# One transformer stack on eight cores: the mean taken from the residual add, the norm's factor applied behind the matmuls, a quantizing pass reordered into two halves

## The chip, the cores and the metric

The kernel runs on all 8 cores of one Trainium2 chip. There are four sequences of 256 tokens; each core computes 128 tokens of one of them through the whole network, with all weights read from HBM by itself. No core talks to another. The time of a run is that of its slowest core, in microseconds of the device, and smaller is better.

## The reference

Eight sublayers follow each other, each with a layer norm ahead of it and a residual add behind it:

```
def layernorm(x): return (x - mean(x)) / sqrt(var(x) + 1e-5)
x = x + L0_xattn(layernorm(x), ctx)   # softmax(layernorm(x @ kv @ kv.T / 16) * gamma + beta)
x = x + L0_ffn(layernorm(x))          # 16 experts, top 4, + shared expert times a sigmoid gate
x = x + L1_xattn(layernorm(x), ctx)   # 16 heads, rotary queries and keys, softmax
x = x + L1_ffn(layernorm(x))          # weights to -1, 0, 1, activations to 8 bits, gate, up, down
x = x + L2_xattn(ctx, layernorm(x))   # (1-g) * layernorm(x) + g * A, A from the context alone
x = x + L2_ffn(layernorm(x))          # 8 small experts, top 2
x = x + L3_xattn(layernorm(x), ctx)   # 16 heads, rotary keys
x = x + L3_ffn(layernorm(x))          # as L0_ffn, top 4 made to sum to 1
```

In the fourth, a weight matrix is divided by the mean of its magnitudes, rounded and clipped to -1, 0, 1; the activations of a token are divided by their largest magnitude over 127, plus 1e-5, and rounded. Everything that reads a layer norm through a matmul is linear in it, so the factor 1/sqrt(var + 1e-5) of a token can be applied to a matmul's result as well as to its input.

## The kernel before

Each engine has its own instruction list, written out by hand; semaphores order them. A core holds its 128 tokens as X, one token to a partition, 256 columns. Stage numbers in the code are 0 to 7, one for each sublayer.

**A norm** is `normalize` on VectorE (L780): BatchNorm statistics of X, their aggregate, the variance plus epsilon in `vare`; GpSimd raises it to the power -1/2 into `rstd` (`norms`, L1328); VectorE writes XN = (X - mean) * rstd (L789). TensorE transposes XN in two matmuls (`ln_transposes`, L409), ScalarE copies the result from PSUM to XT (L1082), and the sublayer's first matmuls read XT. While the norm goes on, TensorE runs `keep_clock` (L416), matmuls whose result nobody reads (12, 4, 10 and 14 in the four places' counts, each count halved for the number issued), and the `fuse` steps, products of weights alone for one of the attentions. The steps of the first attention run in stages 0 to 2 (L433 and L444), those of the last in stages 2 to 6 (L440, L444, L451, L455, L461). ScalarE copies each step's result.

**The mixture layers** (stages 1 and 7) go through 7 groups of hidden columns: gate and up matmuls (L537, weights split into a rounded high part by ScalarE, L1113, and the remainder by VectorE and GpSimd, L877, L1307, L1316; one group with whole weights, L515), the gate function on ScalarE, the product with the expert's score on VectorE (L891), four transposes (L547), the down matmuls (L555). Groups are loaded by SyncE into a ring of four slots. The router (`router`, L829) makes the scores from the logits (L502).

**The attentions** (stages 2 and 6) go through 8 pairs of heads in a software pipeline: in stage 2 queries for four heads (`queries`, L589), their latent form (`wide`, L601), the rotary step on VectorE (L942, L943), `narrow` (L615), in stage 6 `narrow` alone (L620); then scores (L632), the row maximum on VectorE (L950), exponentials on ScalarE (L1224), division (L957, L958), transposes (L644), the weighted sum (L654), output (L662). In stage 2 the three matrices of the quantized layer are prepared in passing: ScalarE sums their magnitudes (L1192) for t = 0, 2, 4, TensorE adds the sums over partitions (`weight_sum`, L700), VectorE rounds each matrix in three passes of 2048 columns (L923, L925, L927), at the pairs given by QUANT_AT.

**The quantized layer** (stage 3) finds the largest magnitude of a token, rounds in three steps over two halves of the columns, transposes, and multiplies by the two gate and up matrices in 8 matmuls (L725); VectorE forms the hidden product in two halves (L1022), takes its largest magnitude over 1024 columns (L1025), rounds and goes through the down matrix (L740). Stage 4 adds the normalised X and the context's matrix (L1045); stage 5 is the small experts' layer (L750, L753, L1283, L1060, L758, L760).

## Time and profile before

| | |
|---|---|
| median of 3 runs | 238.2 us (236.68 to 238.87) |
| the profiled execution's own time | 239.25 us |
| its span, slowest core (core 4) | 237.6 us |
| spans of the eight cores | 233.6 to 237.6 us |
| granted TensorE clock, mean over a core's span | 0.964 (core 4) to 0.985 (core 6) |
| busy: TensorE 86%, VectorE 56%, ScalarE 46%, GpSimd 23% | |

The span runs from a core's first instruction to its last; the execution's own time has 1.65 us around it. A busy share is a mean over stages. A row of a timeline gives the start, the duration, the engine with line and operation, what is written and read, and in brackets how long the engine had been idle and who ended the wait. The granted clock is a share of the full 2.4 GHz; its two levels here are 1.0 and 0.5.

### The profile page before, as it was taken

What the parts mean: (1) busy time and instruction counts of PE and PEld (TensorE: products, weight loads), DVE (VectorE), ACT (ScalarE), POOL (GpSimd) and SP (SyncE); (2) the same over time, 40 slices, a digit from 0 to 9 for tenths busy, and PEclk for the clock granted to TensorE, in tenths of its full rate; (3) what the DMA queues carried; (4) which work ended last, traced back from release to release, by engine and by line L of the source; (5) the groups of instructions that cost most, each with busy time, mean ns of one, the idle gap of its engine ahead of it and who ended that gap; (6) DMA issues with size and microseconds to landing.
All of it is one profiled execution on the core that took longest, in us unless ns stands there. A gap on an engine that the chain in (4) does not pass through costs nothing.

```text
span 237.6 us, 4474 instructions; the slowest of 8 cores (233.6 to 237.6 us)
## 1 busy us (share of the span) xinstructions
PE 204.7 (86%) x1320; PEld 148.9 (63%) x1321; DVE 134.2 (56%) x364; ACT 108.7 (46%) x244; POOL 54.2 (23%) x40
## 2 busy tenths in 40 slices
PE   0977996999996997899978876896989898899995
PEld 0544475787885886776645544564656576578884
DVE  2352798659440388888736754222587524956720
ACT  2143819564131644754355656241595505636310
POOL 1012558566000000000000001017061001927400
PEclk9999997999999999999999999687999999999999
DMA  5999999999999999983259320001305000054300
GB/s 96 294 303 315 340 309 332 307 304 323 325 327 339 329 326 321 246 225 68 90 182 316 116 97 1 3 0 19 157 4 178 3 0 1 0 190 166 90 0 22
DMA packets 8615, 41.94 MB, mean 177 GB/s; under 512 B 1104, under 2 KB 1936, under 8 KB 6416
## 3 DMA queue, kind: packets, MB, share of 16 engines
q1 hardware_dynamic: 8592, 41.66, 56.0%
q8 instruction: 11, 0.18, 0.3%
q14 instruction: 12, 0.10, 0.1%
HBM read 41.53 MB, written 0.13 MB: 175 GB/s over the span
## 4 chain that ended last, share of the span: by engine, by line
PE 58%; DVE 12%; DMA 11%; issue 7%; ACT 5%; SPq 3%; POOL 1%; DVEq 1%; ACTq 0%; POOLq 0%
DMA ringGU<-in_w 11%; PE banks L555 11%; PE banks L537 9%; PE banks L416 4%; PE banks L632 4%; PE banks L662 3%; PE banks L589 3%; PE banks L644 3%; PE banks L654 3%; PE banks L547 3%; PE banks L601 3%; PE banks L620 2%; PE banks L615 2%; PE banks L515 1%; PE banks L444 1%
## 5 line engine op out<-in xcount | busy, mean ns | idle before, releaser
L537 PE MATMUL banks<-WGr,XTr 128*128 128x512 f32 x144 | 37.4, 409 | 0.1
L1328 POOL TENSOR_TENSOR rstd<-vare,minus_half 128x1 f32<-128x1 f32 x9 | 4.9, 548 | 130.7 <-DVE vare L784 123.2
L537 PEld LDWEIGHTS banks<-WGr,XTr 128*128 128x128 f32 x144 | 26.9, 188 | 6.7 <-issue 0.9
L1307 POOL TENSOR_TENSOR WGr<-ringGU,WGr 128x1024 fp32r<-128x1024 f32 x12 | 28.6, 2379 | 3.1 <-ACT WGr L1113 2.7
L1113 ACT CAST WGr<-ringGU 128x1024 fp32r<-128x1024 f32 x24 | 24.4, 1048 | 10.3 <-PE banks L537 5.7
L555 PE MATMUL banks<-ringD,WORK 128*128 128x256 f32 x112 | 27.1, 389 | 0.0
L1316 POOL TENSOR_TENSOR WGr<-ringGU,WGr 128x512 fp32r<-128x512 f32 x12 | 18.4, 1536 | 24.4 <-ACT WGr L1113 24.4
L1224 ACT ACTIVATE WORK<-banks,WORK 128x256 f32<-128x256 f32 x32 | 14.9, 473 | 18.4 <-DVE WORK L950 15.2
L555 PEld LDWEIGHTS banks<-ringD,WORK 128*128 128x128 f32 x112 | 21.1, 197 | 2.5
L950 DVE TENSOR_REDUCE WORK<-banks 128x2 f32<-128x512 f32 x16 | 11.1, 691 | 13.6 <-PE banks L632 11.9
L891 DVE SCALAR_TENSOR_TENSOR WORK<-banks,score,WORK 128x176 f32<-128x176 f32 (+12 forms) x46 | 14.5, 373 | 7.3 <-PE banks L537 5.4
L958 DVE TENSOR_SCALAR WORK<-WORK 128x256 f32<-128x256 f32 x32 | 14.0, 439 | 3.8 <-DVE WORK L957 0.5
L416 PE MATMUL banks<-keys 128*128 128x256 f32 x58 | 15.9, 420 | 0.0
L877 DVE TENSOR_TENSOR WGr<-ringGU,WGr 128x512 fp32r<-128x512 f32 x10 | 11.5, 1146 | 4.5 <-ACT WGr L1113 4.5
L632 PE MATMUL banks<-keys,queries 64*128 64x256 f32 x64 | 11.8, 444 | 2.4 <-ACT queries L1216 2.4
L416 PEld LDWEIGHTS banks<-keys 128*128 128x128 f32 x58 | 11.7, 210 | 2.3 <-issue 0.8
L644 PE MATMUL banks<-ident,WORK 128*128 128x128 f32 x64 | 10.1, 280 | 2.7 <-DVE WORK L958 1.6
L1186 ACT COPY WORK<-banks 128x512 f32<-128x512 f32 x14 | 8.2, 585 | 8.7 <-PE banks L547 8.7
L547 PE MATMUL banks<-ident,WORK 128*128 128x128 f32 x56 | 9.1, 287 | 3.2 <-ACT WORK L1186 2.4
L662 PE MATMUL banks<-PF,WORK 128*128 128x256 f32 x32 | 11.1, 429 | 0.1
L547 PEld LDWEIGHTS banks<-ident,WORK 128*128 128x128 f32 x56 | 6.9, 146 | 6.1 <-issue 5.0
L1232 ACT COPY WORK<-banks 128x512 f32<-128x512 f32 x16 | 9.5, 592 | 2.7 <-PE banks L644 2.7
(199 smaller groups left out, 345.7 us busy)
## 6 DMA issues: line engine op xcount, KB each, us to landing
ringGU<-in_w SPq DMA_DIRECT2D x14, 1024.0 KB, 9.3
ringD<-in_w SPq DMA_DIRECT2D x14, 512.0 KB, 10.4
rawB<-in_B SPq DMA_DIRECT2D x4, 960.0 KB, 24.8
rawB<-in_B SPq DMA_DIRECT2D x4, 896.0 KB, 12.4
rawA<-in_A SPq DMA_DIRECT2D x4, 896.0 KB, 12.8
ringGU<-in_w1ffn SPq DMA_DIRECT2D x3, 1024.0 KB, 17.1
rawA<-in_Wq SPq DMA_DIRECT2D x4, 512.0 KB, 9.6
rawA<-in_Kq SPq DMA_DIRECT2D x4, 384.0 KB, 10.7
```

The source lines that it names most:

```text
L416: mm(bank[:, 0:S], keys[:, 0:P], keys[:, :], start=True, stop=True)
L537: last = mm(bank[:, :], XTr[:, x, k, :], WGr[:, m % 2, y, w, k * GW:(k + 1) * GW], start=(k == 0 and x + y == 0), stop=(k == KD - 1 and x ...
L547: last = tr(PB[4][:, q * P:(q + 1) * P], hid[:, n % 2, q * P:(q + 1) * P], ident[:, :])
L555: last = mm(PB[6][:, 0:D], HT[:, n % 2, q * P:(q + 1) * P], ringD[:, ring_slot(f, g), q * D:(q + 1) * D], start=(g == 0 and q == 0), stop= ...
L632: last = mm(score_banks(l, t)[:, e, :], Q2[own, n % 2, :], keys[own, :], start=True, stop=True)
L644: last = tr(PB[7][:, (k * 2 + e) * P:(k * 2 + e + 1) * P], expw(l, t)[:, e, k * P:(k + 1) * P], ident[:, :])
L662: mm(PB[6][:, 0:D], CCT[:, n % 2, :], PF[:, t, :], start=(t == 0), stop=(t == PAIRS - 1)).then_inc(sem("y_done"), 1)
L891: last = v.scalar_tensor_tensor(hid[:, n % 2, lo:hi], PB[2 + n % 2][:, lo:hi], score[:, e:e + 1], sil[:, n % 2, lo:hi], ALU.mult, ALU.mult)
L1113: sc.copy(WGr[:, m % 2, 0, w, :], ringGU[:, ring_slot(f, g), w * KD * GW:(w + 1) * KD * GW]).then_inc(sem(("gate_high", "up_high")[w]), 1)
L1224: sc.activation(expw(l, t)[:, e, :], score_banks(l, t)[:, e, :], ACT.Exp, bias=nmx[:, n % 2, e:e + 1], accum_out=esum[:, n % 2, e:e + 1]). ...
L1307: g_.tensor_tensor(WGr[:, m % 2, 1, 1, :], ringGU[:, ring_slot(f, g), o:2 * o], WGr[:, m % 2, 0, 1, :].bitcast(F32), ALU.subtract)\
L1316: g_.tensor_tensor(WGr[:, m % 2, 1, 0, GW:2 * GW], ringGU[:, ring_slot(f, g), GW:2 * GW], WGr[:, m % 2, 0, 0, GW:2 * GW].bitcast(F32), ALU ...
```

## The change

**The norm.** The residual adds also sum X over its columns (`accum_out=xsum`). `centre` replaces `normalize` ahead of stages 1, 2, 5, 6 and 7: VectorE writes 256 X - sum in two halves, TensorE transposes each half as it comes, VectorE itself copies XT. ScalarE, which no longer copies XT, squares the centred row with its accumulator as `vare` (`squares`), and GpSimd takes its power -1/2. The factor then goes in behind the matmuls: as the `scale` of the exponentials, of the gate functions, of the router's exponentials, into the scores of the experts, and, in the attentions, into the negated maxima through one more ScalarE instruction for a pair (L1274 of the changed kernel). Stage 0 keeps its norm. In stage 4 the subtraction and the add of the matrix go ahead of the wait for `rstd`.

```diff
+            def centre(stage_, scales):
+                c = CENTRED.index(stage_)
+                for k in range(KD):
+                    v.tensor_scalar(XN[:, k * P:(k + 1) * P], X[:, k * P:(k + 1) * P], float(D), xsum, ALU.mult, ALU.subtract).then_inc(sem("centred"), 1)
+                norms[0] += 1
+                dve.wait_ge(sem("centred_T"), c + 1)
+                v.tensor_copy(XT[:, :, :].rearrange("p k s -> p (k s)"), PB[0][:, 0:KD * P]).then_inc(sem("centred_copied"), 1)
+                if scales:
+                    dve.wait_ge(sem("rstd_ready"), norms[0])
+                    v.tensor_scalar(half_rstd, rstd[:, 0:1], 0.5, None, ALU.mult)
+                    v.tensor_scalar(rstd2, rstd[:, 0:1], rstd[:, 0:1], None, ALU.mult)
+                    link(v.tensor_scalar(minus_rstd, rstd[:, 0:1], -1.0, None, ALU.mult))
...
-            def transposed(n):
-                act.wait_ge(sem("ln_T"), n + 1)
-                sc.copy(XT[:, :, :].rearrange("p k s -> p (k s)"), PB[0][:, 0:KD * P]).then_inc(sem("xt_done"), 1)
+            def squares(stage):
+                act.wait_ge(sem("centred"), 2 * CENTRED.index(stage) + 2)
+                sc.activation(twork_row, XN[:, :], ACT.Square, scale=1.0 / 16.0, accum_out=vare[:, :]).then_inc(sem("squared"), 1)
...
+                    sc.activation(nmr[:, n % 2, :], nmx[:, n % 2, :], ACT.Copy, scale=rstd[:, 0:1]).then_inc(sem("bias_ready"), 1)
+                    act.wait_ge(sem("bias_ready"), n + 1)
                     for e in range(2):
-                        sc.activation(expw(l, t)[:, e, :], score_banks(l, t)[:, e, :], ACT.Exp, bias=nmx[:, n % 2, e:e + 1],
+                        sc.activation(expw(l, t)[:, e, :], score_banks(l, t)[:, e, :], ACT.Exp, bias=nmr[:, n % 2, e:e + 1], scale=rstd[:, 0:1],
```

**Fuse steps and fillers.** The last two steps of the first attention leave the loop of stage 2: one goes between the transposes and the first queries, the other behind them. The steps of the last attention are spread anew over stages 3 to 6, and the filler matmuls shrink.

```diff
-WARM_ATTENTION_NORM = (12, 10)
-WARM_DOWN_NORM = 4
-WARM_EXPERTS_HIDDEN = 6
+WARM_ATTENTION_NORM = (4, 0)
+WARM_EXPERTS_HIDDEN = 4
 WARM_FIRST_PAIRS = 4
-WARM_FFN_NORM = 14
-MAGNITUDES_AT = (0, 2, 4)
-SUMS_AT = (1, 3, 5)
-QUANT_AT = ((2, 3, 3), (4, 5, 6), (7, 8, 8))
+WARM_FFN_NORM = 4
+SUMS_AT = (2, 4, 6)
+QUANT_AT = ((3, 4, 5), (6, 7, 8))
...
-        FUSE_DRAIN, FUSE_NORM, FUSE_HIDDEN, FUSE_DOWN, FUSE_EXPERTS, FUSE_QUERIES = range(2), range(2, 7), range(7, 12), range(12, 17), range(17, 19), range(19, 20)
+        FUSE_DRAIN, FUSE_NORM, FUSE_HIDDEN, FUSE_DOWN, FUSE_EXPERTS = range(2), range(2, 6), range(6, 11), range(11, 15), range(15, 18)
+        FUSE_QUERIES, FUSE_LAST = range(18, 19), range(19, 20)
```

**The quantized matrices.** Magnitudes are summed in halves of 1024 columns, one half at each of t = 0 to 5. The third matrix is no longer rounded inside the loop: two passes follow the loop's last division, the third goes into stage 3. The loads of stage 7's first groups wait for one matrix each, not for all three.

**The quantized layer.** The scale is made from the centred row and sqrt(var + eps) (a second power on GpSimd, `std`), so that the normalised row is not written; the gate and up matmuls go by column half (gate 0, up 0, gate 1, up 1), and the hidden product's largest magnitude is taken half by half.

```diff
-                normalize(3, farthest)
-                link(v.tensor_scalar(amax, amax, rstd[:, 0:1], None, ALU.mult))
-                link(v.tensor_scalar(xs, amax, 1.0 / 127.0, 1e-5, ALU.mult, ALU.add))
-                link(v.reciprocal(xr, xs))
-                dve.wait_ge(sem("ln_x"), 4)
+                link(v.tensor_scalar(amax, amax, 1.0 / 127.0, None, ALU.mult))
+                dve.wait_ge(sem("std_ready"), 1)
+                link(v.scalar_tensor_tensor(scaled, std, 1e-5, amax, ALU.mult, ALU.add))
+                link(v.reciprocal(xr, scaled))
...
+                weights_quantized(WQ_ORDER[2], 2)
```

Two places show how the lists move. TensorE at the start of stage 2, before; rawA holds the attention's weights, rawB those of the fuse steps, WORK the queries:

```order
L589 MATMUL banks<-XT,rawA 128x128 x7
L601 MATMUL banks<-WORK,rawA 96x128 [waits qh_copied,rope_read]
L601 MATMUL banks<-WORK,rawA 96x128 x3
L433 MATMUL banks<-rawB 96x64 [waits fuse_copied,b_full3]
L433 MATMUL banks<-rawB 96x64 x7
L444 MATMUL banks<-rawB 64x256 [waits b_full3]
L444 MATMUL banks<-rawB 64x256 x3
L615 MATMUL banks<-WORK,rotated 64x128 [waits rope_read]
L615 MATMUL banks<-WORK,rotated 64x128 x7
L700 MATMUL banks<-wstat,ones 128x1 [waits w_abs,qh_copied,ones_set]
```

And now, somewhat later in the same list:

```order
L630 MATMUL banks<-WORK,rotated 64x128 [waits q_copied,rope_read]
L630 MATMUL banks<-WORK,rotated 64x128 x7
L604 MATMUL banks<-XT,rawA 128x128 [waits a_full2,qh_copied]
L604 MATMUL banks<-XT,rawA 128x128 x7
L714 MATMUL banks<-wstat,ones 128x1 [waits w_abs,qh_copied,ones_set]
L714 MATMUL banks<-wstat,ones 128x1
L647 MATMUL banks<-keys,queries 128x256 [waits q_copied,exp_done]
```

The two fuse steps are gone from between `wide` and `narrow`, and the first sum over partitions, which needs the queries' bank copied, now stands directly behind a `queries` (L604 is what L589 was).

ScalarE between the quantized layer and the small experts, before (MFT, GF, MF are results of fuse steps; the ACTIVATE on minus_half is the one that loads the table of the exponential):

```order
L1102 COPY MFT<-banks 128x512 [waits fuse_done]
L1096 COPY PF<-banks 128x512 [waits fuse_done]
L1104 COPY MF<-banks 128x2x256 [waits fuse_done]
L1121 ACTIVATE small<-minus_half 128x1
L1082 COPY XT<-banks 128x256 [waits ln_T]
L1283 ACTIVATE pr,small<-banks,small 128x8 [waits logits2_max]
```

And now:

```order
L1137 COPY rotated<-banks 128x256 [waits fuse_done]
L1145 COPY MFT<-banks 128x512 [waits fuse_done]
L1164 ACTIVATE small<-minus_half 128x1
L1125 ACTIVATE twork,vare<-XN 128x257 [waits centred]
L1335 ACTIVATE pr,small<-banks,small,rstd 128x8 [waits logits2_max,rstd_ready]
```

The table load stood ahead of the copy of XT and now stands ahead of the squares, and the exponential also waits for the factor that comes out of them.

## Rows read from the trace of the kernel before

**Rows 1.** The timeline of core 4, the norm ahead of stage 2 (columns as above)

```profile
66.60 0.42 DVE L911 SCALAR_TENSOR_TENSOR X<-banks,X 128x256 f32<-128x256 f32 x1 [2.09 <-PE banks L555]
67.13 0.43 DVE L782 BATCH_NORM_STATS2 st<-X 128x6 f32<-128x256 f32 x1
68.91 0.41 DVE L789 TENSOR_SCALAR XN<-X,mv,rstd 128x256 f32<-128x256 f32 x1 [0.80 <-POOL rstd L1328]
69.46 0.41 PE L409 MATMUL banks<-ident,XN 128*128 128x128 f32 x2 [0.39 <-DVE XN L789]
69.96 0.37 ACT L1082 COPY XT<-banks 128x256 f32<-128x256 f32 x1 [4.68 <-PE banks L409]
70.73 2.02 PE L589 MATMUL banks<-XT,rawA 128*128 128x128 f32 x16 [0.86 <-ACT XT L1082]
```

**Rows 2.** The same timeline, early in stage 1

```profile
34.51 1.99 ACT L1113 CAST WGr<-ringGU 128x1024 fp32r<-128x1024 f32 x2 [4.40 <-DMA ringGU<-in_w]
37.13 0.63 PE L547 MATMUL banks<-ident,WORK 128*128 128x128 f32 x4 [1.59 <-ACT WORK L1186]
```

**Rows 3.** The same timeline, TensorE's fuse steps and its waits in stage 2

```profile
73.58 1.09 PE L601 MATMUL banks<-WORK,rawA 128*96 128x128 f32 x8 [0.82 <-ACT WORK L1209]
77.25 0.90 PE L433 MATMUL banks<-rawB 64*96 64x64 f32 x16
78.08 1.08 PE L444 MATMUL banks<-rawB 128*64 128x256 f32 x8
89.56 0.70 PE L632 MATMUL banks<-keys,queries 64*128 64x256 f32 x4 [0.80 <-ACT queries L1216]
93.57 1.69 PE L589 MATMUL banks<-XT,rawA 128*128 128x128 f32 x13 [1.24 <-DVE wstat L916]
119.94 0.63 PE L644 MATMUL banks<-ident,WORK 128*128 128x128 f32 x4 [1.63 <-DVE WORK L958]
```

**Rows 4.** The same timeline, ScalarE and VectorE in stage 2 and at its end

```profile
85.50 0.58 ACT L1209 COPY WORK<-banks 128x512 f32<-128x512 f32 x1 [1.76 <-PE banks L589]
115.55 1.23 DVE L927 TENSOR_SCALAR WBdown<-ringGU 128x2048 bf16<-128x2048 f32 x1
125.12 0.42 DVE L984 TENSOR_TENSOR X<-X,banks 128x256 f32<-128x256 f32 x1 [5.44 <-PE banks L662]
```

**Rows 5.** The same timeline, stages 3 and 4

```profile
135.28 1.22 DVE L1025 TENSOR_REDUCE small<-WORK 128x1 f32<-128x1024 f32 x1
144.96 0.48 DVE L1045 SCALAR_TENSOR_TENSOR X<-XN,small,AXsum 128x256 f32<-128x256 f32 x1 [0.17 <-DVE AXsum L1043]
```

**Rows 6.** The same timeline, stage 5

```profile
146.50 1.28 ACT L1121 ACT_TABLE_LOAD   x1
150.36 0.27 ACT L1283 ACTIVATE pr<-banks,small 128x8 f32<-128x8 f32 x1 [1.61 <-DVE small L1051]
150.53 0.19 ACT L1283 ACTIVATION_READ_ACCUMULATOR pr<-banks,small 128x1 f32 x1
154.79 2.93 PE L416 MATMUL banks<-keys 128*128 128x256 f32 x6
157.51 0.42 PE L758 MATMUL banks<-ident,a 128*128 128x128 f32 x1
```

**Rows 7.** The same timeline, the start of stage 6 and of stage 7

```profile
161.76 1.27 DVE L789 TENSOR_SCALAR XN<-X,mv,rstd 128x256 f32<-128x256 f32 x1 [0.80 <-POOL rstd L1328]
165.78 0.70 PE L632 MATMUL banks<-keys,queries 64*128 64x256 f32 x4
201.60 1.06 DVE L845 TENSOR_SCALAR score<-pk,small 128x16 f32<-128x16 f32 x1
205.02 0.63 PE L547 MATMUL banks<-ident,WORK 128*128 128x128 f32 x4 [0.79 <-DVE WORK L891]
```

**Rows 8.** Windows, core 4, then core 0: window, length, busy by engine, clock, DMA

```profile
149.00:159.50 10.50, 9.21 (x36) 6.59 (x37) 1.64 (x10) 3.13 (x9) 0.00 (x0) 0.53 0.00 0
...
142.00:146.00 4.00, 4.00 (x29) 2.59 (x26) 2.08 (x7) 0.96 (x2) 1.08 (x2) 0.60 0.00 0
```

More of the change, by code:

```diff
@@ L146, in build @@
         amax, xs, xr, sg, su, hmax, hs, hr, ys = (small[:, n:n + 1] for n in range(8, 17))
+        minus_rstd, half_rstd, rstd2, scaled, std, xsum, kept = (small[:, n:n + 1] for n in range(17, 24))
         pr = sb("pr", [P, EX])
@@ L225, in build @@
         CCT = take(2 * P).rearrange("p (q s) -> p q s", q=2)
-        nmx, esum, einv = (take(4).rearrange("p (q e) -> p q e", q=2) for _ in range(3))
+        nmx, nmr, esum, einv = (take(4).rearrange("p (q e) -> p q e", q=2) for _ in range(4))
         Q2 = queries2[:, :, :]
@@ L410, in ln_transposes, with centred_transposes @@
                 last.then_inc(sem("ln_T"), 1)
+            def centred_transposes(stage):
+                c = CENTRED.index(stage)
+                for kk in range(KD):
+                    pe.wait_ge(sem("centred"), 2 * c + kk + 1)
+                    last = tr(PB[0][:, kk * P:(kk + 1) * P], XN[:, kk * P:(kk + 1) * P], ident[:, :])
+                last.then_inc(sem("centred_T"), 1)
             def keep_clock(count, bank=PB[0]):
@@ L574, in attention @@
                 keep_clock(WARM_ATTENTION_NORM[l])
-                ln_transposes(stage)
-                pe.wait_ge(sem("xt_done"), TRANSPOSED.index(stage) + 1)
+                centred_transposes(stage)
+                if l == 0:
+                    fuse(0, FUSE_FILL[:1])
+                else:
+                    fuse(1, FUSE_LAST)
+                pe.wait_ge(sem("centred_copied"), CENTRED.index(stage) + 1)
                 base = l * PAIRS
@@ L671, in attention @@
                         wide(t)
-                    if l == 0 and t == 1:
-                        fuse(0, FUSE_FILL)
                     if 0 <= t - 1 < PAIRS:
@@ L699, in weight_sum @@
                     pe.wait_ge(sem("w_scaled"), n)
-                mm(PB[0][:, m:m + 1], ones[:, :], wabs[:, m:m + 1], start=True, stop=True).then_inc(sem("w_summed"), 1)
+                for half in range(2):
+                    last = mm(PB[0][:, m:m + 1], ones[:, :], wabs[:, 2 * m + half:2 * m + half + 1], start=(half == 0), stop=(half == 1))
+                last.then_inc(sem("w_summed"), 1)
             def adjacency():
@@ L1186, in ffn, with magnitudes, attention @@
                         sc.copy(HT[:, (n - 1) % 2, :], PB[4][:, :]).then_inc(sem("ht_copied"), 1)
[L1188 to L1196 removed]
+            def magnitudes(n, half):
+                m, cols = WQ_ORDER[n], slice(half * I1, (half + 1) * I1)
+                act.wait_ge(sem(f"w1ffn_loaded{m}"), 16)
+                sc.activation(MF[:, half, :], rF[:, m, cols], ACT.Abs, accum_out=wabs[:, 2 * m + half:2 * m + half + 1]).then_inc(sem("w_abs"), 1)
+                act.wait_ge(sem("w_abs"), 2 * n + half + 1)
+            def attention(l, stage):
                 if l == 0:
@@ L1199, in attention @@
                 else:
-                    gate_up_high(1, 0)
+                    high(1, 0, 0)
                     fuse(1, FUSE_QUERIES)
-                transposed(n_T)
+                squares(stage)
+                if l == 0:
+                    fuse(0, FUSE_FILL[:1])
+                else:
+                    fuse(1, FUSE_LAST)
+                    high(1, 0, 1)
                 base = l * PAIRS
@@ L1247, in attention @@
                         exps(t - 2)
-                    if l == 0 and t == 1:
-                        fuse(0, FUSE_FILL)
                     if l == 0 and 0 <= t - 1 < PAIRS:
@@ L1322, in ffn, with power, norm @@
                         up_low(g)
-            def norms(some):
-                for n in some:
-                    pool.wait_ge(sem("var_ready"), n + 1)
-                    g_.tensor_tensor(rstd[:, :], vare[:, :], minus_half[:, :], ALU.pow).then_inc(sem("rstd_ready"), 1)
+            def power(result, exponent, done):
+                g_.tensor_tensor(result, vare[:, :], exponent[:, :], ALU.pow).then_inc(sem(done), 1)
+            def norm(signal, count):
+                pool.wait_ge(sem(signal), count)
+                power(rstd[:, :], minus_half, "rstd_ready")
+            g_.memset(plus_half[:, :], 0.5)
             g_.memset(minus_half[:, :], -0.5).then_inc(sem("half_set"), 1)
             pool.wait_ge(sem("half_set"), 1)
-            norms(range(3))
+            norm("var_ready", 1)
+            norm("var_ready", 2)
+            norm("squared", 1)
             ffn(0, range(NG))
-            norms(range(3, 8))
+            norm("squared", 2)
+            pool.wait_ge(sem("var_ready"), 3)
+            power(std, plus_half, "std_ready")
+            norm("var_ready", 3)
+            norm("var_ready", 4)
+            norm("squared", 3)
+            norm("squared", 4)
             ffn(1, range(2))
-            norms(range(8, 9))
+            norm("squared", 5)
+            pool.wait_ge(sem("scored"), 1)
             ffn(1, range(2, NG))
```

184 lines of the change are left out of this document (100 added, 84 removed).

## The prediction

> **What bounds the kernel now.** I read the busy shares first: TensorE 86%, so what can be won is its idle time, its fillers, and time at the lower clock. Then I took its waits in order of time and, at each norm, the timeline of all engines. At a norm the whole chain is exposed: from the start of the residual add to the first queries pass 4.13 us (66.60 to 70.73), of which statistics, power and XN are over half [rows 1]. In stage 2 five waits of TensorE stand out, all made by other engines: 0.82, 0.80, 1.24, 1.63 us and the one behind the norm [rows 1, 3]; the other cores show the same ones. Between 149 and 159.5 us core 4 ran at half clock with TensorE busy 9.21 of 10.5 us [rows 8]. Stage 1 is different: at 34.51 ScalarE has waited 4.40 us for weights from HBM [rows 2].
>
> **Stage 1: nothing.** XT comes some 0.6 us earlier, since VectorE's copy no longer queues behind a cast. Against that, the router's exponentials now also wait for squares, power and three scale instructions, about 1 us later than before, and ScalarE's next cast, GpSimd's remainder and the first hidden product are queued behind them. Both ends vanish: the casts of group 3 start when its weights land, and TensorE waits 1.59 us for the copy behind them [rows 2]. Cover 1.6 us, lateness about 1; were the cover gone it would cost that 1 us. Range 0 to +1, taken 0.
>
> **Stage 2, the norm: -1.8.** After the change: add 0.42, reading its accumulator, gap 0.11, two halves 0.41 together, 0.14 to TensorE, the second transpose 0.20, gap 0.09, VectorE's copy 0.42 (as the add of the same size out of PSUM), 0.14 [rows 1]. The read of an accumulator on VectorE is in no row: 0 at the lower end, ScalarE's 0.19 [rows 6] as the nearest; I take 0.19. That makes 2.12. But the fuse step of 0.90 [rows 3] now stands where 0.65 would be idle, so 2.37 against 4.13.
>
> **Stage 2, the loop: -4.3.** The two steps leave it, 0.90 and 1.08; the second now covers the wait of 0.82 and overruns it by 0.26: -1.7 [rows 3]. The wait of 0.80 was for a copy queued behind magnitudes over 2048 columns; halves leave 0.2: -0.6. The wait of 1.24 was for the second sum's scale, and queries(3) now needs only the first: -1.2. The wait of 1.63 came from two passes of the rounding (1.23 each [rows 4]) ahead of the last maximum; one pass for a pair was hidden before, and the third matrix's two passes fit into VectorE's 5.44 us ahead of the add [rows 4]: -1.6. Against it a new wait: the first sum over partitions now stands directly behind queries(2) and needs its copy (0.1 + 0.58 [rows 4] + 0.15): +0.8; scores(1) and all behind are queued on it. The two later sums have transposes and a weighted sum between. ScalarE's new instruction for a pair, about 0.3 with its wait (estimated from ScalarE's 0.19 plus the 0.1 gap), is hidden here, where a pair takes 4.6 us.
>
> **Stage 3: -0.1.** Without XN 0.33 us are won ahead of the rounding, and 0.2 go back in the extra product for the scale. The half order would save half of the 1.22 us reduction [rows 5]. But the third matrix's last pass, 1.23 us [rows 4], now stands on VectorE ahead of exactly these products. Bounds -0.7 and +0.6; by adding VectorE's list up, the second reduction ends 0.1 earlier than before.
>
> **Stage 4: -0.6.** Behind the power stood XN (0.41), the matrix's add (0.41) and two gaps before X [rows 1, 5]; now one 128x1 product with its wait, 0.3.
>
> **Stage 5: -2.0.** TensorE could start 1.7 earlier, but the exponential needs the factor, and the squares stand behind the table load [rows 6]. With one fuse copy fewer in front the load starts about 145.5, ends 146.8; activation 0.2, squares 0.36 and read 0.19, GpSimd 0.15 + 0.55, scales 0.4, maximum and read 0.45: exponential about 149.25, against 150.36; one dependent step behind it is gone, 0.3. TensorE's side: three fuse steps and two fillers against two and three, at the same half clock its transpose moves from 157.51 to 154.8, 2.7 earlier; at full clock the other chain gives about as much. 0.7 of that is stages 3 and 4.
>
> **Stage 6: -1.4.** From the add at 159.46 to the first scores at 165.78 pass 6.3 us, of them 1.27 for an XN that takes 0.41 elsewhere [rows 1, 7]. The chain of 2.12 would win over 3, but on ScalarE squares, the last fuse copy and a cast of 1.04 now stand between XT and the first query's copy, so scores begin 4.6 after the add: -1.8. The new instruction lengthens the fill and the drain by 0.4 together; in the steady part (3.3 us for a pair) ScalarE has room.
>
> **Stage 7: -2.3.** TensorE's first group starts 1.9 earlier. The scores decide: exponential 0.9 earlier, one dependent step fewer (0.3), the division to the scores 0.2 instead of 1.06 [rows 7], since GpSimd now waits for them; little else changes. TensorE's transposes at 205.02 [rows 7] move by 2.3. What is behind is TensorE back to back.
>
> That last instruction is long only beside a GpSimd one, as is XN of 1.27; were it something else, 0.9 of the sum would go. The Trainium skill (SBUF — State Buffer, section "SBUF: two separate sides") has it as an exclusive lock of a port pair held for a whole instruction; by that rule the 0.9 is real, and the trace agrees with it.
>
> **Sum:** 1.8 + 4.3 + 0.1 + 0.6 + 2.0 + 1.4 + 2.3 = 12.5 us; the accumulator reads are in it. The profiled execution of 239.25 us would become 226.75; it stood 1.05 above the median of 238.2, so the median becomes **225.7**.
>
> **The rivals.** *A, the clock pays more (0.14).* Fillers go: 13 of them fewer, each 0.43 us. Core 0 shows what a drop costs: 4 us at 0.60 with TensorE busy all the time [rows 8], so half of the time at half clock is lost. Two more drops of 7 us: +7, 232.7. For it: drops come behind norms where TensorE rests; against: the rests themselves shrink by half.
>
> *B, the clock pays less (0.10).* Shorter rests, no drop in stage 5: the 10.5 us at 0.53 [rows 8] give back up to 4.9; 221.
>
> *C, ScalarE's new work is not hidden (0.09).* 16 pairs times 0.3 us: +4.8, 230.5. In stage 6 ScalarE's copy held TensorE here and there; for stage 2 little speaks for it.
>
> *D, slower, by the clock alone (0.05).* The place is TensorE between stages 4 and 7, where the norm's fillers are nearly gone and the queries then run in short pieces: each of four norms followed by a drop, and that of stage 6 not recovering through the 29 us loop. It decides from 25 us of added half clock, which cost 12.5; at 30 us, 15: 240.7. Against it: after each norm before the change the clock came back, and stage 6 is dense.
>
> *E, the squares need a table of their own (0.05).* A load is 1.28 us [rows 6]; five squares in between exponentials or gate functions make ten, +12.8: 238.5. Against: copies, magnitudes and tanh run under either table in the trace without one. The Trainium skill (ScalarE: Activation LUTs, section "Table sets: the hidden batching unit") names relu, copy, identity and abs as in every set, square not among them, and puts a switch at about 2.7 us; by that figure the time would be about 252.
>
> **How the numbers follow.** The forecast has 0.57. The range takes in my bounds (stage 1's +1, stage 3's -0.7 to +0.6, reads at 0 or double, the sum of a dozen small estimates that tend to be too kind by a fifth) and reaches to B and nearly to A: **221 to 232.5**. About 1% is what a measurement here tells from no change. Faster by over 1% are the forecast, A, B and C: 0.90; E is within 1%: 0.05; D slower: 0.05.
>
> **What would show it.** Right: from the add to the first queries 2.4 us; a wait of about 0.8 at the first sum over partitions; no wait of 1.2 or 1.6 in stage 2; the add of stage 2 some 6 us earlier; no added table loads; the exponential of stage 5 tied to GpSimd's power; a score division of 0.2 in stage 7. Wrong would make it: a rise in the time at half clock, group 3's weights landing late enough for a chain of 1 us to show, ScalarE as the last to release TensorE in stage 6's steady part, or an accumulator read much longer than 0.2.

## The result

The changed kernel takes **230.95 us** (median of all five runs, 229.93 to 239.65) against 238.2. The ratio of its runs to those of the kernel before is 0.968, with a 95% interval from 0.963 to 0.972; runs in a slower state of the chip are left out of this ratio, and of all ratios and medians of the experiments. By the medians that is 7.3 us; the forecast was 12.5 us, 225.7. The direction, the range (221 to 232.5) and most of the places were right; the size was not, and the question is where five microseconds went.

The profiled execution took 230.95 us; its slowest core is core 1, not core 4. Spans and granted clock of the cores of the changed kernel:

```profile
core 0: 224.9 us, clock 0.985
core 1: 229.1 us, clock 0.970
core 2: 226.8 us, clock 0.977
core 3: 224.7 us, clock 0.992
core 4: 226.5 us, clock 0.985
core 5: 227.3 us, clock 0.985
core 6: 225.8 us, clock 0.992
core 7: 225.8 us, clock 0.992
```

The median core went from 235.5 to 226.2 us, 9.3 us earlier, the slowest from 237.6 to 229.1, 8.5. A core that fared badly hides what a change does to the others, so I compare stage by stage: from the start of one residual add on VectorE to the start of the next, as the median of eight cores. The last column says what the prediction had for the stage.

| stage | before | changed | difference | predicted |
|---|---|---|---|---|
| 0 and 1 (end of stage 1) | 66.64 | 66.41 | -0.2 | 0 |
| 2, norm and loop | 57.09 | 53.91 | -3.2 | -6.1 |
| 3 | 15.48 | 17.48 | +2.0 | -0.1 |
| 4 | 3.28 | 2.98 | -0.3 | -0.6 |
| 5 | 13.66 | 9.33 | -4.3 | -2.0 |
| 6 | 34.41 | 33.83 | -0.6 | -1.4 |
| 7 | 41.25 | 39.61 | -1.6 | -2.3 |

(Medians of single stages, so they add up to -8.2, while the median of the last add moved from 232.86 to 223.68, 9.2.) Stage 2 is the cleanest to read: on seven of eight cores before, and on all eight after, it takes the same time within 0.05 us. The eighth is core 4, from which I had taken my rows: its stage 2 took 58.52 us, with a stretch at half clock just ahead of the add.

**Stage 2's norm did what was expected.** The timeline of core 3 of the changed kernel, to be held against [rows 1]:

```profile
66.64 0.42 DVE L943 SCALAR_TENSOR_TENSOR X<-banks,X 128x256 f32<-128x256 f32 x1 [2.09 <-PE banks L566]
66.99 0.08 DVE L943 DVE_READ_ACCUMULATOR X<-banks,X 128x1 f32 x1
67.19 0.48 DVE L811 TENSOR_SCALAR XN<-X,small 128x128 f32<-128x128 f32 x2
67.62 0.49 PE L420 MATMUL banks<-ident,XN 128*128 128x128 f32 x2 [0.23 <-DVE XN L811]
68.16 0.90 PE L444 MATMUL banks<-rawB 64*96 64x64 f32 x16
68.22 0.42 DVE L814 COPY XT<-banks 128x256 f32<-128x256 f32 x1 [0.55 <-PE banks L420]
68.98 0.49 PE L604 MATMUL banks<-XT,rawA 128*128 128x128 f32 x2
```

From the add to the first queries are 68.98 - 66.64 = 2.34 us; 2.37 were predicted, 4.13 it had been. The copy of XT is done at 68.64 and waits for the fuse step, as predicted. Reading an accumulator on VectorE takes 0.08 us, not 0.19.

**The loop of stage 2 did not.** On core 3 the waits of TensorE there, as the changed kernel has them (one of 0.25 left out), with three rows of VectorE and one of ScalarE that explain the last two; they answer to [rows 3, 4]:

```profile
77.29 0.70 PE L647 MATMUL banks<-keys,queries 64*128 64x256 f32 x4 [0.51 <-ACT queries L1265]
...
83.02 0.58 PE L714 MATMUL banks<-wstat,ones 128*128 128x1 f32 x4 [0.98 <-ACT WORK L1258]
...
107.23 0.70 PE L647 MATMUL banks<-keys,queries 64*128 64x256 f32 x4
...
107.39 1.22 DVE L957 TENSOR_SCALAR ringGU<-ringGU 128x2048 f32<-128x2048 f32 x1
108.85 0.69 DVE L982 TENSOR_REDUCE WORK<-banks 128x2 f32<-128x512 f32 x1 [0.24 <-DVE ringGU L957]
110.84 0.16 DVE L989 RECIPROCAL WORK<-WORK 128x1 f32<-128x1 f32 x1 [1.30 <-ACT WORK L1277]
111.19 0.26 ACT L1265 COPY queries<-banks 128x128 f32<-128x128 f32 x1
...
111.69 0.70 PE L647 MATMUL banks<-keys,queries 64*128 64x256 f32 x4 [0.93 <-ACT queries L1265]
...
116.81 0.63 PE L659 MATMUL banks<-ident,WORK 128*128 128x128 f32 x4 [0.72 <-DVE WORK L990]
```

The scores of pair 6 are done at 107.93. Their maximum on VectorE could start then; it starts at 108.85, because a rounding pass of 1.22 us had started at 107.39. Behind the maximum stand ScalarE's factor, two exponentials, and only then the copy of the last pair's query (111.19), for which the last scores wait 0.93 us. A second pass stands ahead of the last maximum in the same way, and the last transposes wait 0.72. Yet VectorE sits idle for 1.30 us right behind the maximum, waiting for the exponentials. The pass stands on the wrong side of it.

**Stage 3 became longer.** VectorE on core 3, from the rounding pass (L959) on; before, the reduction of [rows 5] was one of 1.22 us and the pass was not here:

```profile
125.98 1.22 DVE L959 TENSOR_SCALAR WBdown<-ringGU 128x2048 bf16<-128x2048 f32 x1
...
128.83 0.75 DVE L1060 SCALAR_TENSOR_TENSOR WORK<-banks,small,WORK 128x512 f32<-128x512 f32 x1 [0.18 <-issue]
129.69 0.69 DVE L1064 TENSOR_REDUCE WORK<-WORK 128x1 f32<-128x512 f32 x1
130.63 0.75 DVE L1060 SCALAR_TENSOR_TENSOR WORK<-banks,small,WORK 128x512 f32<-128x512 f32 x1 [0.25 <-DVE WORK L1064]
131.48 0.69 DVE L1064 TENSOR_REDUCE small<-WORK 128x1 f32<-128x513 f32 x1
```

From the first product to the end of the second reduction are 132.17 - 128.83 = 3.34 us. In whole order on the same core before the change it had been 2.74 (products 130.92 to 132.33, reduction 132.44 to 133.66): where VectorE itself is the bound the halves save nothing, and two reductions of 0.69 with a gap of 0.25 take longer than one of 1.22.

**Half clock moved.** Every core now has a stretch of 3.4 us at half clock between 125.9 and 139.4 us. Before, core 4 had one there, on cores 0 and 6 one began at 138.3 us, and five cores had none. In stage 5 all eight had spent 3 to 10 us at half clock before; now three do (0, 1 and 2), and on core 4 a stretch begins at the stage's end. Core 1, the slowest, over stages 3 and 5 of the changed kernel (columns as in [rows 8]):

```profile
core 1: us, PE busy (x) PEld busy (x) DVE busy (x) ACT busy (x) POOL busy (x), PEclk, DMA share, GB/s
125.00:140.00 15.00, 10.74 (x99) 7.95 (x100) 9.90 (x27) 6.75 (x15) 0.27 (x1) 0.89 0.39 141
140.00:156.00 16.00, 13.39 (x66) 8.06 (x63) 5.18 (x26) 7.78 (x19) 2.00 (x4) 0.68 0.00 0
```

0.68 over 16 us is 10 us at half clock; core 1 needs 11.1 us for stage 5, and the five cores without a stretch inside that stage 8.3 to 9.5.

### The profile page after: what moved, and what is told of

The parts are those of the page before. It is cut to its first block, busy times and chain, and to the rows that moved or that the text cites. A ratio compares the mean times of both kernels' runs of the same rounds, so it can differ in the third digit from the quotient of the medians.

```text
span 229.1 us, 4496 instructions; the slowest of 8 cores (224.7 to 229.1 us)
## 1 busy us (share of the span) xinstructions
PE 198.6 (87%) x1293; PEld 143.0 (62%) x1293; DVE 133.3 (58%) x383; ACT 119.1 (52%) x271; POOL 54.8 (24%) x42
## 4 chain that ended last, share of the span: by engine, by line
PE 52%; DVE 14%; DMA 11%; ACT 9%; issue 8%; SPq 4%; DVEq 1%; POOL 1%; ACTq 0%; POOLq 0%
PE banks L566 11%; DMA ringGU<-in_w 11%; PE banks L548 10%; PE banks L604 3%; ACT WORK L1277 3%; PE banks L558 3%; PE banks L647 3%; PE banks L677 2%; PE banks L669 2%; PE banks L455 2%; PE banks L659 2%; DVE WORK L982 2%; PE banks L616 2%; PE banks L427 2%; PE banks L635 2%
## 5 line engine op out<-in xcount | busy, mean ns | idle before, releaser
L1359 POOL TENSOR_TENSOR WGr<-ringGU,WGr 128x1024 fp32r<-128x1024 f32 x12 | 29.4, 2448 | 3.4 <-ACT WGr L1156 3.4
L566 PE MATMUL banks<-ringD,WORK 128*128 128x256 f32 x112 | 26.2, 379 | 0.0
L566 PEld LDWEIGHTS banks<-ringD,WORK 128*128 128x128 f32 x112 | 20.3, 190 | 2.3
L1368 POOL TENSOR_TENSOR WGr<-ringGU,WGr 128x512 fp32r<-128x512 f32 x12 | 17.3, 1444 | 14.9 <-ACT WGr L1156 10.2
L982 DVE TENSOR_REDUCE WORK<-banks 128x2 f32<-128x512 f32 x16 | 11.1, 692 | 14.6 <-PE banks L647 13.1
L1277 ACT ACTIVATE WORK<-banks,WORK,rstd 128x256 f32<-128x256 f32 x32 | 17.9, 562 | 1.5
L990 DVE TENSOR_SCALAR WORK<-WORK 128x256 f32<-128x256 f32 x32 | 12.8, 400 | 3.4
L909 DVE TENSOR_TENSOR WGr<-ringGU,WGr 128x512 fp32r<-128x512 f32 x10 | 13.3, 1330 | 2.3 <-ACT WGr L1156 2.3
L647 PE MATMUL banks<-keys,queries 64*128 64x256 f32 x64 | 11.2, 425 | 3.7 <-ACT queries L1265 3.7
L659 PE MATMUL banks<-ident,WORK 128*128 128x128 f32 x64 | 10.1, 280 | 3.0 <-ACT WORK L1285 2.3
L1274 ACT ACTIVATE WORK<-WORK,rstd 128x2 f32<-128x2 f32 x16 | 4.8, 299 | 13.6 <-DVE WORK L982 10.1
L677 PE MATMUL banks<-PF,WORK 128*128 128x256 f32 x32 | 11.1, 429 | 0.1
L455 PE MATMUL banks<-rawB 128*64 128x256 f32 x64 | 10.0, 437 | 1.0 <-ACT rotated L1134 1.0
```

Source lines behind the costliest of these rows:

```text
L455: last = mm(bank[(q % 2) * C:(q % 2 + 1) * C, (q // 2) * D:(q // 2 + 1) * D], rKv[:, g, q, :], rWo[:, g, q, :], start=True, stop=True)
L566: last = mm(PB[6][:, 0:D], HT[:, n % 2, q * P:(q + 1) * P], ringD[:, ring_slot(f, g), q * D:(q + 1) * D], start=(g == 0 and q == 0), stop= ...
L647: last = mm(score_banks(l, t)[:, e, :], Q2[own, n % 2, :], keys[own, :], start=True, stop=True)
L659: last = tr(PB[7][:, (k * 2 + e) * P:(k * 2 + e + 1) * P], expw(l, t)[:, e, k * P:(k + 1) * P], ident[:, :])
L677: mm(PB[6][:, 0:D], CCT[:, n % 2, :], PF[:, t, :], start=(t == 0), stop=(t == PAIRS - 1)).then_inc(sem("y_done"), 1)
L982: v.tensor_reduce(nmx[:, n % 2, :], score_banks(l, t), AX.X, ALU.max, negate=True)\
```

## The experiments

Three theories stood against each other. **V**: the missing time was lost in VectorE's list (passes ahead of maxima, the pass and the halves in stage 3) and at the new wait of the first sum. **S**: ScalarE's new work is not hidden (my rival C). **K**: the clock took it (my rival A).

**The passes between maximum and norm.**

```diff
-QUANT_AT = ((3, 4, 5), (6, 7, 8))
+QUANT_AT = ((3, 4, 5), (6, 8, 9))
...
+                    if l == 0 and t >= PAIRS:
+                        for n, steps in enumerate(QUANT_AT):
+                            for step, at in enumerate(steps):
+                                if t == at:
+                                    weights_quantized(WQ_ORDER[n], step)
                     if 0 <= t - 2 - l < PAIRS:
                         norm(t - 2 - l)
```

> The changed kernel, with the two last rounding passes of stage 2 put between a pair's maximum and its norm (where VectorE waits 1.3 us for the exponentials) instead of behind a norm, ahead of the next maximum. Theory V (the gain that is missing in stage 2 was lost in VectorE's queue: a pass of 1.22 us ahead of each of the last two maxima): the wait of 0.93 us at the last scores falls under 0.3, the one of 0.72 at the last transposes to 0.1, stage 2 from add to add on an undisturbed core goes from 53.9 to about 52.4 us, and the whole from 230.9 to about 229.4. Rival S (ScalarE's longer chain, factor and slower exponentials, sets these waits): they fall by 0.2 at most, stage 2 stays at 53.7 or more. Rival K (the clock decides): the stage moves by less than the difference between cores.

Stage 2 went from 53.91 to 52.45 us (52.44 to 52.53 on the eight cores). Core 4 of this kernel:

```profile
108.10 0.69 DVE L982 TENSOR_REDUCE WORK<-banks 128x2 f32<-128x512 f32 x1 [0.67 <-PE banks L647]
108.71 1.22 DVE L957 TENSOR_SCALAR ringGU<-ringGU 128x2048 f32<-128x2048 f32 x1
110.10 0.16 DVE L989 RECIPROCAL WORK<-WORK 128x1 f32<-128x1 f32 x1 [0.17 <-ACT WORK L1283]
...
110.94 0.70 PE L647 MATMUL banks<-keys,queries 64*128 64x256 f32 x4 [0.20 <-ACT queries L1271]
...
115.27 0.66 PE L659 MATMUL banks<-ident,WORK 128*128 128x128 f32 x4
```

The wait of 0.93 is 0.20, the one of 0.72 is gone, the maximum waits for TensorE instead of a pass. Theory V, to the tenth. The whole is 228.7 us beside 240.57 for the kernel before, by two runs only (228.47 and 228.93), too few to tell 1.5 us by.

**The third matrix's last pass out of stage 3** (`range(2)` made `range(3)` behind the loop, the call in stage 3 deleted).

> The changed kernel, with the last rounding pass of the third matrix behind its other two at the end of stage 2, out of stage 3. Theory V: VectorE waits 1.50 us for the add there, the pass takes 1.22 and is hidden; in stage 3 everything behind it on VectorE moves up, so stage 3 from add to add goes from 16.8 to about 15.4 us, stage 2 grows by 0.1 at most; whole 229.5. Rival K: stage 3 became longer by its stretch at half clock (127 to 130 us), so it stays above 16.3. A third reading, that the pass was hidden beside TensorE's products: no change.

230.25 us, ratio 0.957 (0.951 to 0.963). Stage 3 lasts 16.3 us on the three cores whose stretch at half clock comes early in it and 17.05 on four where it comes late (16.81 on the eighth), against 16.8 and 17.55: 0.5 us, not 1.4. Stage 2 did not grow. With the pass gone VectorE reaches the first product early and waits for what it multiplies (core 1 of this kernel, where this line has the number 1059):

```profile
128.66 0.75 DVE L1059 SCALAR_TENSOR_TENSOR WORK<-banks,small,WORK 128x512 f32<-128x512 f32 x1 [1.09 <-PE banks L740]
```

Most of the pass had been hidden in that wait. V had the place right and the size wrong by the cover.

**No factor in the softmaxes.** The scores are used unscaled in stages 2 and 6.

```diff
-                    sc.activation(nmr[:, n % 2, :], nmx[:, n % 2, :], ACT.Copy, scale=rstd[:, 0:1]).then_inc(sem("bias_ready"), 1)
-                    act.wait_ge(sem("bias_ready"), n + 1)
...
-                        sc.activation(expw(l, t)[:, e, :], score_banks(l, t)[:, e, :], ACT.Exp, bias=nmr[:, n % 2, e:e + 1], scale=rstd[:, 0:1],
+                        sc.activation(expw(l, t)[:, e, :], score_banks(l, t)[:, e, :], ACT.Exp, bias=nmx[:, n % 2, e:e + 1],
```

> The changed kernel without the norm's factor in the softmaxes of stages 2 and 6: no instruction for factor times maximum, and exponentials without a scale (the softmax is then of unscaled scores; everything else is computed). It takes 0.4 us off the chain of a pair and 0.1 off each exponential. Theory V: it shows only where ScalarE's chain is exposed, at the last two pairs of stage 2 and at the fill, the cast and the drain of stage 6: stage 2 shorter by 1.0 to 1.5, stage 6 by 0.6 to 1.5, whole 228.5 to 229.5. Rival S: it shows in every pair, 16 times 0.6, some 9 us: 222. Clock alone: nothing.

Stage 2 took 52.55 us, 1.36 less; stage 6 in the median 32.82, 1.0 less (32.7 to 32.8 on the five cores without a stretch at half clock in it). Rival S (0.6 in each of 16 pairs) is out: 2.4 us in all, in the places that V named. In stage 2 it is the same time that the passes cost: shortening the chain behind the maximum (1.36) or starting it earlier (1.46) nearly empties the same two waits (0.93 to 0.13, 0.72 to 0.29 on core 4 here). The whole is 228.6 us, from three runs between 226.15 and 229.03.

**The kernel before with the few fillers of the changed one.**

```diff
-WARM_ATTENTION_NORM = (12, 10)
-WARM_DOWN_NORM = 4
-WARM_EXPERTS_HIDDEN = 6
-WARM_FFN_NORM = 14
+WARM_ATTENTION_NORM = (4, 0)
+WARM_DOWN_NORM = 0
+WARM_EXPERTS_HIDDEN = 4
+WARM_FFN_NORM = 4
```

> The kernel before with the fillers of the changed kernel (4 and 0 ahead of the attention norms instead of 12 and 10, none instead of 4 in stage 3, 4 instead of 6 in stage 5, 4 instead of 14 ahead of stage 7; two of these numbers are one matmul). Theory V: the fillers held the clock in rests of 3 to 4 us, which this kernel still has, so more stretches at half clock come, 3 to 10 us more of them in a core, at a cost of 1 to 4 us: 239 to 242. If the fillers do nothing, 238.2 within 1. If they only stand in the way, 1 us faster.

Slower by over 1%: 243.8 us beside 240.57, ratio 1.014 (1.007 to 1.021). Core 1 of it (span 242.3 us), and the same window of core 1 of the kernel before:

```profile
70.00:80.00 10.00, 8.26 (x37) 7.81 (x38) 1.28 (x2) 0.96 (x2) 0.00 (x0) 0.53 1.00 329
150.00:170.00 20.00, 14.20 (x56) 9.31 (x57) 4.75 (x15) 5.55 (x15) 5.35 (x4) 0.57 0.10 27
200.00:207.00 7.00, 6.39 (x18) 5.25 (x18) 3.08 (x15) 2.87 (x7) 1.28 (x1) 0.52 0.00 1
```

```profile
70.00:80.00 10.00, 8.40 (x88) 7.61 (x88) 2.57 (x4) 4.23 (x8) 0.00 (x0) 1.00 0.99 323
```

Behind three norms whose fillers went, TensorE is now at half clock (at 70 us on five of the eight cores), where the kernel before had 1.00 (here) or shorter stretches. In the long rests of the kernel before, then, the fillers are worth some 3 us. The changed kernel has no stretch at 70 us on any core, with the same few fillers: its rest there is half as long, and a fuse step stands in it. No run tells these two apart.

**The changed kernel itself,** as a base beside the next three.

> The changed kernel itself, unaltered, as the base for the runs beside it on the same chip. All theories: 230 to 232 us, stage 2 from add to add 53.9, stage 3 16.8 or 17.5 by where its stretch at half clock falls, every core with such a stretch between 125 and 139 us.

229.95 us beside 239.28 for the kernel before: ratio 0.961 (0.954 to 0.968). Stage 2 53.91 again, stage 3 16.78 on two cores and 17.6 to 17.8 on six.

**The first two sums in another bank.**

```diff
+            return PB[0][:, m:m + 1] if n == 2 else PB[6][:, D + m:D + m + 1]
...
-                pe.wait_ge(sem("qh_copied"), min(SUMS_AT[n] // 2 + 2, NHG))
+                if n == 2:
+                    pe.wait_ge(sem("qh_copied"), NHG)
...
-                    last = mm(PB[0][:, m:m + 1], ones[:, :], wabs[:, 2 * m + half:2 * m + half + 1], start=(half == 0), stop=(half == 1))
+                    last = mm(sum_column(n), ones[:, :], wabs[:, 2 * m + half:2 * m + half + 1], start=(half == 0), stop=(half == 1))
```

The queries also lose their wait for the scales of these sums; the first output matmul, which writes bank 6, has it instead.

> The changed kernel, with the first two sums over partitions written to free columns of bank 6 instead of bank 0, so that they need not wait until ScalarE has copied the queries out of bank 0, and the queries need not wait for their scale. Theory V: the new wait of 0.98 us at the first sum goes, and with it 1.0 us of stage 2 (53.9 to 52.9); nothing else moves. Rival S (the second scores would wait for ScalarE's chain anyway, which the sum's wait only covered): the wait moves to the second scores, stage 2 stays above 53.5.

The sum now follows on core 4 without a wait:

```profile
79.52 2.05 PE L606 MATMUL banks<-XT,rawA 128*128 128x128 f32 x16
81.41 0.50 PE L720 MATMUL banks<-wstat,ones 128*128 128x1 f32 x4
81.84 0.70 PE L649 MATMUL banks<-keys,queries 64*128 64x256 f32 x4
```

Stage 2 took 52.74 us, 1.17 less; the scores behind the sum wait for nothing. 228.99 us in the median, beside 229.95; the intervals of the two ratios (0.952 to 0.964, 0.954 to 0.968) overlap, so it is the stage that shows it.

**Stage 3 in whole order,** with the third matrix's last pass moved as above.

```diff
-                for c in range(2):
-                    for m in range(2):
+                for m in range(2):
+                    for c in range(2):
...
-                    link(v.tensor_reduce(result, own, AX.X, ALU.max, apply_absolute_value=True))
+                link(v.tensor_reduce(hmax, hq[:, 0:I1], AX.X, ALU.max, apply_absolute_value=True))
```

> The changed kernel with the third matrix's last pass in stage 2 (as in the run on that pass alone) and with stage 3's half order undone: both columns blocks of a matrix one after the other and one reduction over 1024 columns, as in the kernel before. Against the run on the pass alone this tells what the half order is worth. Theory V: VectorE is the bound here and two reductions of 0.69 with a gap of 0.25 cost 0.4 to 0.6 us more than one of 1.22, so stage 3 goes from 16.3 or 17.05 to 15.7 or 16.5, and to 15.2 on a core without a stretch at half clock. Rival H (the half order saves half a reduction, as I predicted): stage 3 becomes 0.6 longer, 16.9 or 17.6.

Stage 3 became 15.7 to 16.1 us on seven cores, 16.7 on one, against 16.3 to 17.05 with the pass moved alone: the half order cost 0.6 where no half clock interferes (15.67 against 16.28). My expectation of 15.2 without a stretch was 0.5 too low (core 0 has none in stage 3 and takes 15.67). Yet the whole was no faster, 231.63 us, ratio 0.967 (0.960 to 0.974): in the profiled execution cores 0, 4 and 6 fell into stretches of 10 to 21 us at half clock, and their stage 5 took 11.2 to 13.9 us. What was won in stage 3 was lost again by the clock behind it.

**Fillers in the rests of stages 3 and 5.** 1, 2 and 3 matmuls ahead of three of stage 3's groups of matmuls and 2 ahead of stage 5's norm (each number below is halved), with the waits moved that free their banks:

```diff
+FILL3 = (2, 4, 6, 4)
...
+                keep_clock(FILL3[0], PB[1])
...
+                keep_clock(FILL3[1], PB[1])
...
+                keep_clock(FILL3[2], PB[2])
...
+                keep_clock(FILL3[3], PB[0])
```

> The changed kernel with fillers in TensorE's rests of stage 3 and ahead of stage 5's norm: 1, 2 and 3 matmuls ahead of the transposes of the input, of the gate and up products and of the transposes of the hidden values, 2 ahead of the norm (as the kernel before had there). Theory K (the rests make the clock fall, and that is part of what is missing): the stretch at half clock between 125 and 139 us goes on most cores, stage 3 falls by 0.7 to 1.5 us, and the stretches of 142 to 155 become rarer; whole 1 to 3 us faster than the changed kernel beside it. Theory V alone: the fillers stand in rests and cost under 0.3; the stretch stays, stage 3 stays at 16.8 or 17.5.

Not one core has a stretch at half clock between 125 and 156 us. Core 1:

```profile
125.00:140.00 15.00, 12.80 (x114) 9.20 (x116) 10.65 (x31) 7.67 (x16) 0.55 (x1) 1.00 0.39 142
140.00:156.00 16.00, 13.41 (x85) 8.59 (x81) 5.68 (x26) 9.56 (x25) 5.41 (x5) 1.00 0.00 0
```

Stage 3 takes 16.76 us on all eight, stage 5 8.3 or 8.6 instead of 8.6 to 10.8. The profiled spans lie between 224.6 and 226.0 us, while the base's reached 228.3; the median is 228.8 against 229.95, with ratios of 0.957 (0.950 to 0.963) and 0.961 (0.954 to 0.968), which do not tell the two apart by themselves. It also settles stage 3: without any half clock it is 16.76, 1.28 longer than before. That is VectorE's list, 0.5 the pass and 0.6 the halves, 0.2 not taken apart. A stretch early in it costs nothing, since TensorE is not the bound there; a late one, over the down products (1.87 us instead of 1.09), costs the other 0.8.

**One filler alone,** the 4 ahead of stage 5's norm that the change had taken out.

> The changed kernel with only the filler that the change took out ahead of stage 5's norm (4, two matmuls). It tells whether its loss brought the stretches of stage 5. Theory K1 (this one filler): stretches of 142 to 155 us vanish, those between 125 and 139 stay; stage 5 at 8.6 on all cores, whole 229.3 against 230. Theory K2 (they follow from the rests of stage 3): stretches of both places stay as in the changed kernel, stage 5 at 9.5 in the median.

228.5 us, ratio 0.951 (0.947 to 0.954). The stretches of stage 3 stay on all cores, those between 142 and 155 us vanish on all cores, where the changed kernel had them on four of eight in its first profile and on seven in its second; stage 5 takes 8.3 to 9.1 us. Theory K1. Core 1 of this run has 0.89 and then 1.00 where the changed kernel had 0.89 and 0.68. In this kernel, the two matmuls that the change had saved there are enough to keep stage 5 from falling. In the kernel before they stood there too, and all eight cores fell in that stage: the filler alone does not decide it.

**Everything together, without and with the fillers.** Between, third pass, sums, whole order; and in stage 6 ScalarE's two casts of 1.0 us go to two pairs instead of one.

```diff
-                    if l == 1 and t == SPLIT_AT:
-                        gate_up_high(1, 1)
+                    if l == 1 and t in (SPLIT_AT, SPLIT_AT + 1):
+                        high(1, 1, t - SPLIT_AT)
```

> The same as the run with everything, without the fillers. Theory K: the same stages 2 and 3 within 0.8, but stretches at half clock between 125 and 155 us come back, stage 5 at 8.3 to 12 us by core, the slowest core 2 to 5 us later; whole 226 to 228. If the fillers don't matter: the two runs within 0.5 us.

> The changed kernel with everything that the runs pointed to: rounding passes between maximum and norm, the third matrix's last pass in stage 2, the first two sums in bank 6, stage 3 in whole order with one reduction, the fillers of stages 3 and 5, and in stage 6 the two casts of 1.0 us one pair apart instead of together. Theory V with K, added up from the single runs: stage 2 from 53.9 to 51.3 (1.45 and 1.2 less), stage 3 to 15.7, stage 5 at 8.6, no stretch at half clock between 125 and 155 us, stage 6 0.5 less by the casts: last add on the median core at 217.5 to 218.5, whole 224 to 225.5. Were the gains not additive (the same wait reached by two ways), stage 2 stays above 52.2 and the whole at 226 or more.

Without fillers 226.5 us (ratio 0.943, 0.938 to 0.947), with them **223.95 us** (0.932, 0.929 to 0.935), both beside 240.64 for the kernel before. So the fillers are worth 2.6 us there. Without them seven of eight cores have a stretch at half clock between 124 and 150 us, with them none. The gains add up: stage 2 51.27 us (53.91 - 1.46 - 1.17 = 51.28), stage 3 15.64, stage 5 8.3 to 8.6, stage 6 33.03, 0.8 less, which can only come from the casts, though they were not run alone. The cores with fillers:

```profile
core 0: 221.3 us, clock 0.992
core 1: 220.5 us, clock 1.000
core 2: 220.8 us, clock 0.999
core 3: 221.9 us, clock 0.992
core 4: 220.5 us, clock 1.000
core 5: 221.3 us, clock 1.000
core 6: 220.4 us, clock 1.000
core 7: 220.6 us, clock 1.000
```

They lie within 1.5 us of each other, where those of the changed kernel lay within 4.4. Two of them still have one stretch of 3.4 us in stage 7, and the six runs lie between 223.2 and 224.9 us: what is left to luck is small. Against the changed kernel, whose ratio was 0.961 and 0.968 in its two sets of runs, this is some 3 to 4% more.

## Why the prediction was right, and where it was not

Its steps, in its own order:

- **Stage 1, nothing:** held. The end of stage 1 moved by 0.2 us.
- **Stage 2's norm, -1.8:** held, 2.34 us against 2.37.
- **Stage 2's loop, -4.3: the step that failed.** On core 3 it was -1.4 (from the first queries to the add, 53.00 to 51.61), so 2.9 are missing. Of its five terms the fuse steps (-1.7: first queries to first scores 9.88 to 8.31, -1.6), the wait of 0.80 (now 0.25), the wait of 1.24 (gone) and the new wait at the first sum (0.8 predicted, 0.98) held. The last term, "the wait of 1.63 ... -1.6", was mis-sized: 0.72 of it stayed, and a new wait of 0.93 at the last scores stood in its place, so it gave 0.2 instead of 1.6. I had written that one pass for a pair "was hidden before". It nearly was (the last scores waited 0.22 us behind one), while a maximum did not have ScalarE's longer chain behind it. Two changes, each hidden by itself, shared one cover: the experiments take away either and get the same 1.4 us. That is 1.4 of the 2.9. Another 0.6 is work that I left out: a sum is now two matmuls, 0.43 to 0.51 us from start to start, three times, 1.44 in all, where it had been 0.21 to 0.38, 0.87 in all. A wait of 0.26 at the first scores became 0.51. The small errors of the terms that held come to 0.3; the last 0.3 is not taken apart.
- **Stage 3, -0.1 with bounds -0.7 and +0.6:** +1.28 by VectorE alone, outside my bounds, and 0.8 more on most cores by the clock. I had added VectorE's list up and given the half order a saving of half a reduction. But the list is the bound, so two reductions with a gap cost 0.6; and the pass came on top.
- **Stage 4, -0.6:** -0.6 on three cores (2.68 us), -0.3 on five (2.98). Stages 4 and 5 together do not show the difference: in the run with fillers they are 2.68 and 8.6 or 2.99 and 8.3 on every core.
- **Stage 5, -2.0:** -4.3. Every core had 3 to 10 us of it at half clock before; now five have none or only its last moment. This is my rival B, confined to one stage, and the kernel before shows how large it is. Core 4 went from the add to the exponential before its clock had been down for long, 150.36 - 144.96 = 5.40 us [rows 5, 6], and core 6 from the exponential to the next add at full clock, 155.44 - 149.91 = 5.53:

```profile
149.91 0.27 ACT L1283 ACTIVATE pr<-banks,small 128x8 f32<-128x8 f32 x1 [1.20 <-DVE small L1051]
155.44 0.42 DVE L1062 SCALAR_TENSOR_TENSOR X<-banks,X 128x256 f32<-128x256 f32 x1 [3.04 <-PE banks L760]
```

  Together 10.9 us, my estimate of the old stage without half clock. The new one takes 8.3 or 8.6 without, so the chain gave 2.3 to 2.6, the forecast's 2.0 and a little; the rest of the 4.3 is the clock, which took 2.7 before and 0.9 now.
- **Stage 6, -1.4:** -0.6 between cores at full clock. The start held: add to first scores 6.32 to 4.40 us (core 0 before, core 3 after), -1.9. The loop grew by 1.4 and not 0.4, and the run without the factor gives 1.0 to 1.1 of it back. The waits of TensorE behind the first scores account for it: 0.23, 0.95, 0.16 and 0.86 us before (core 0), 0.23, 0.54, 1.10, 0.37, 0.32 and 1.08 now (core 3), all of the latter on copies of ScalarE. So 1.0 of the 1.4 arose around ScalarE's two casts, in the steady part, where the forecast gave ScalarE room; with the casts a pair apart 0.8 of it is gone, the factor still in place.
- **Stage 7, -2.3:** -1.6. The forecast's own terms (0.9, 0.3 and 0.86) add up to 2.1. The scores came 2.0 earlier, and TensorE's first transposes too (11.20 to 9.17 us behind the add, core 3). From there to the end 0.4 was lost again; no run took that apart, and it stays open.

The score division of 1.06 us [rows 7] takes 0.29 now that GpSimd waits for it. The collision itself is not gone from the kernel: in stage 6 of core 3, beside a remainder of 2.35 us on GpSimd, a division of VectorE lasts 1.83 us that takes 0.35 elsewhere.

```profile
164.63 2.35 POOL L1359 TENSOR_TENSOR WGr<-ringGU,WGr 128x1024 fp32r<-128x1024 f32 x1
165.30 1.83 DVE L990 TENSOR_SCALAR WORK<-WORK 128x256 f32<-128x256 f32 x1
```

The Trainium skill (SBUF — State Buffer, section "SBUF: two separate sides") describes these two engines' shared ports as locked for as long as an instruction of one of them uses them; the trace agrees, the division ends 0.15 us after the remainder.

**The rivals.** A (the clock pays more) was right on new stretches, which every core has in stage 3, but B's gain in stage 5 outweighed them; I priced the two as alternatives, and they happened together, in neighbouring stages. (17 fillers are gone, not the 13 of the forecast: the trace of core 3 has 58 of their matmuls before and 24 after, two to a filler.) C (ScalarE's work not hidden) is 1.0 of stage 6, and in stage 2 shows only together with the passes. D needed a stage 6 that does not recover; nothing like it. E is out:

```profile
L1164 ACT ACT_TABLE_LOAD x5 | 6.4, 1283 | 1.3 <-POOL minus_half L1385 1.3
```

Five loads on core 3 of the changed kernel, and as many before. The squares brought none, and a load takes 1.28 us, not the 2.7 that the prediction quotes.

Core 4 was also the wrong core to hold a forecast against. Its stages 2 (58.52 us) and 3 (16.57) were together 2.5 us longer than those of most other cores, with a stretch at half clock in each that no edit took away as such; in the new profile core 1 has its own. Seven cores agreed within 0.03 us in stage 2, which I could have seen by measuring the stage on each.

## What to carry to other kernels

When one change makes a chain longer and another puts work in front of it, ask of both together whether the slack is enough; each alone had been covered here. Put periodic side work where the engine already waits inside a step, not at its end ahead of the next step's first instruction: that one move gave 1.46 us. And count the fillers with the rests: behind the shortened rest of stage 2 fewer were enough, but taking the last two matmuls out of another cost stage 5 its clock on three to seven cores, and putting a few into rests was worth 2.6 us of 226.5 and made the eight cores alike.

## What the runs showed of the hardware

- An accumulator of VectorE is read in 0.08 us; ScalarE's takes 0.19.
- An exponential over 128x256 with its scale taken from a column instead of a constant takes 0.56 us against 0.47 (562 against 472 ns, mean of 32 on core 3), and ScalarE's multiplication of a 128x2 tile 0.30.
- How little separates a core that keeps its clock from one that doesn't: with stage 5's rest filled by two matmuls, none of eight cores fell there; without them three did, for 3.4 to 10.3 us.
- Half clock costs nothing where TensorE is not the bound: 3.4 us of it early in stage 3 left the stage at 16.76 us, as without any; the same stretch over the down products made it 17.55.
